# Weight staging that borrows half of the residual: one loan in two parts, the first given back early

## The diff under test

The two staging buffers in ACC are laid apart, so that buffer 2 lies in tiles 8 to 11 and buffer 3 in tiles 12 to 15. Buffer 2 takes pieces until piece 95 and is then given up: x for tiles 8 to 11 is fetched when its last store is done, behind the load of piece 99. From piece 96 on the pieces go through buffers 0, 1 and 3; x for tiles 12 to 15 comes back after the last piece, and VectorE waits for it ahead of the last four tiles, after attention. The pieces are also dealt out anew between the scatters.

```diff
--- before.py
+++ after.py
@@ -216,7 +216,7 @@
 
         XLATE = ACC[:, TT // 2:TT, :].rearrange("p t n -> p (t n)")
         STAGE = [WST[:, 3 * PART // 2 * j:3 * PART // 2 * (j + 1)] for j in range(2)] \
-            + [XLATE[:, 3 * PART // 2 * j:3 * PART // 2 * (j + 1)] for j in range(2)]
+            + [XLATE[:, 4 * D * j:4 * D * j + 3 * PART // 2] for j in range(2)]
         PF = [t[:, 0:PART] for t in STAGE]
         PH = [t[:, PART:3 * PART // 2].bitcast(bf16) for t in STAGE]
 
@@ -272,7 +272,7 @@
         dve_msum = sem("dve_msum"); dve_idx = sem("dve_idx"); dve_meta = sem("dve_meta"); pool_token = sem("pool_token")
         hi_cast = [sem(f"hi_cast{j}") for j in range(len(CASTS))]
         p_loaded = [sem(f"p_loaded{j}") for j in range(NSET)]
-        pool_lo = sem("pool_lo"); x_again = sem("x_again")
+        pool_lo = sem("pool_lo"); x_again = [sem(f"x_again{j}") for j in range(2)]
         lo_stored = [sem(f"lo_stored{j}") for j in range(NSET)]
 
         scattered = [sem(f"scattered{j}") for j in range(4)]
@@ -307,11 +307,15 @@
 
         COUNT = slice(SPARE.start, SPARE.start + 1)
 
-        PARTS_BEFORE = (70, 79, 88, 97, 117, 126, 132, 132, 132, 132, 132, 132)
+        PARTS_BEFORE = (70, 77, 84, 91, 102, 107, 112, 117, 126, 130, 132, 132)
         PARTS = [(e, q) for e in [E, E + 1] + list(range(E)) for q in range(NPART)]
 
+        LENT = 96
+        SET_OF = [n % NSET if n < LENT else (0, 1, 3)[(n - LENT) % 3] for n in range(len(PARTS))]
+        USES = [SET_OF[0:n].count(SET_OF[n]) for n in range(len(PARTS))]
+
         def parts_of(s):
-            return -(-(len(PARTS) - s) // NSET)
+            return SET_OF.count(s)
 
         block = ctx.enter_context(nc.Block())
 
@@ -343,9 +347,9 @@
 
             def part_in(n):
 
-                (e, q), s = PARTS[n], n % NSET
+                (e, q), s = PARTS[n], SET_OF[n]
                 if n >= NSET:
-                    eng.wait_ge(lo_stored[s], 16 * (n // NSET))
+                    eng.wait_ge(lo_stored[s], 16 * USES[n])
                 elif n == 2:
                     eng.wait_ge(dve_xn, TT)
                 if q == 0:
@@ -356,19 +360,32 @@
                 eng.dma_start(PH[s], w_parts[e, :, PART * q:PART * (q + 1)]).then_inc(p_loaded[s], 16)
 
             def part_out(n):
-                (e, q), s = PARTS[n], n % NSET
+                (e, q), s = PARTS[n], SET_OF[n]
                 eng.wait_ge(pool_lo, n + 1)
                 eng.dma_start(w_parts[e, :, WALL + PART * q:WALL + PART * (q + 1)], PH[s]).then_inc(lo_stored[s], 16)
 
-            for n in range(len(PARTS)):
+            def x_back(j):
+
+                eng.wait_ge(lo_stored[2 + j], 16 * parts_of(2 + j))
+                t = TT // 2 + TB * j
+                eng.dma_start(ACC[:, t:t + TB, :], x_in[P * t:P * (t + TB), :].rearrange("(t p) n -> p t n", p=P))\
+                   .then_inc(x_again[j], 16)
+
+            for n in range(LENT):
                 if n >= NSET - 1:
                     part_out(n - (NSET - 1))
                 part_in(n)
-            for n in range(len(PARTS) - (NSET - 1), len(PARTS)):
+            part_out(LENT - 3)
+            for n in range(LENT, len(PARTS)):
+                part_out(n - 2)
+                part_in(n)
+                if n == LENT + 3:
+                    x_back(0)
+            for n in range(len(PARTS) - 2, len(PARTS)):
                 part_out(n)
-            for s in range(NSET):
+            for s in (0, 1):
                 eng.wait_ge(lo_stored[s], 16 * parts_of(s))
-            eng.dma_start(ACC[:, TT // 2:TT, :], x_in[S // 2:S, :].rearrange("(t p) n -> p t n", p=P)).then_inc(x_again, 16)
+            x_back(1)
 
             eng.wait_ge(pe_qk, 2 * NB * NG * KC)
             for s in range(2):
@@ -488,8 +505,8 @@
                                            in_=xr, in_offset=None).then_inc(scattered[i % 4], 16)
 
             def low_half(n):
-                s = n % NSET
-                eng.wait_ge(p_loaded[s], 32 * (n // NSET + 1))
+                s = SET_OF[n]
+                eng.wait_ge(p_loaded[s], 32 * (USES[n] + 1))
                 eng.tensor_tensor(PH[s], PF[s], PH[s], ALU.subtract).then_inc(pool_lo, 1)
 
             n = 0
@@ -1226,7 +1243,7 @@
             def residual(i):
                 eng.wait_ge(pe_op, i + 1)
                 if i == TT // 2:
-                    eng.wait_ge(x_again, 16)
+                    eng.wait_ge(x_again[0], 16)
                 link(eng.scalar_tensor_tensor(out=ACC[:, i, :], in0=M0[:, 0:D], scalar=tg[:, 0:1], in1=ACC[:, i, :],
                                               op0=ALU.mult, op1=ALU.add))
                 link(eng.bn_stats(stats[:, :], ACC[:, i, :]))
@@ -1373,6 +1390,7 @@
             eng.wait_ge(pe_h2t, TT - TB)
             LAST = range(TT - TB, TT)
             eng.wait_ge(pe_op, TT)
+            eng.wait_ge(x_again[1], 16)
             for j, i in enumerate(LAST):
                 link(eng.scalar_tensor_tensor(out=ACC[:, i, :], in0=OPL[j], scalar=tg[:, 0:1], in1=ACC[:, i, :],
                                               op0=ALU.mult, op1=ALU.add))
```

## What the kernel has to compute

```python
x = x + tanh(g_xattn) * xattn(layernorm(x), ctx, ctx, w_q, w_k, w_v, w_o)
x = x + tanh(g_ffn) * ffn(layernorm(x), gate_w, gate_bias, Wg, Wu, Wd, Sg, Su, Sd)
# xattn: softmax(q k^T / 4) v, by head, then w_o
# ffn, per row: 8 of 64 experts chosen by sigmoid scores, by group; rw are their weights
#   sum over e of rw[e] * (silu(x Wg[e]^T) * (x Wu[e]^T)) Wd[e]^T  +  the shared expert, the same way
```

## The kernel as it stood

| | |
|---|---|
| median of three executions | 1279.03 us |
| the profiled execution | 1275.07 us |
| its span in the trace | 1273.5 us |
| TensorE (matmul) busy | 1053.8 us, 83% |
| VectorE busy | 781.4 us, 61% |
| ScalarE busy | 722.0 us, 57% |
| GpSimd busy | 498.7 us, 39% |
| chain that ended last | PE 29%, DMA 25%, DVE 13%, issue 10%, POOL 8% |

### One profiled run, no edit

One profiled execution on the slowest core, in us unless ns is written; L12 is line 12 of the kernel. 1 busy time (PEld: TensorE's weight loads), 2 busy tenths in 40 slices (PEclk: granted clock), 3 DMA queues, 4 the chain that ended last, 5 costly groups with the idle time before them and its releaser, 6 DMA issues.

```text
span 1273.5 us, 26335 instructions
## 1 busy us (share of the span) xinstructions
PE 1053.8 (83%) x7365; PEld 542.9 (43%) x7366; DVE 781.4 (61%) x2276; ACT 722.0 (57%) x1170; POOL 498.7 (39%) x509
## 2 busy tenths in 40 slices
PE   5777699999999999189975667799988999998954
PEld 2455111132222222022233435576766667766733
DVE  2859111179987897065755664566666666666646
ACT  3436499988898878268832222355555555555510
POOL 3024035555766656733320242144433344334410
PEclk9959799999999999689986778799999999999988
DMA  9999578888787787611160011377597656476478
GB/s 250 213 227 291 179 205 253 253 252 250 232 237 236 233 250 229 204 69 55 56 232 0 37 66 45 88 237 229 172 291 228 219 186 201 140 240 203 114 297 337
DMA packets 125030, 246.27 MB, mean 193 GB/s; under 512 B 15952, under 2 KB 79056, under 8 KB 122576
## 3 DMA queue, kind: packets, MB, share of 16 engines
q1 hardware_dynamic: 76864, 158.92, 39.9%
q0 software_dynamic: 22752, 61.07, 17.1%
q10 hardware_dynamic: 25344, 25.42, 7.3%
HBM read 201.59 MB, written 94.23 MB: 232 GB/s over the span
## 4 chain that ended last, share of the span: by engine, by line
PE 29%; DMA 25%; DVE 13%; issue 10%; POOL 8%; ACTq 4%; ACT 4%; SPq 3%; another core or an unknown queue 2%; DVEq 1%; POOLq 0%
PE SP L715 14%; DMA weight_parts<-WST 7%; DMA WST<-weight_parts 6%; PE M L715 6%; PE PVB L715 5%; POOL dispatch_rows L487 4%; POOL WST L493 3%; DMA ACC<-weight_parts 3%; DMA expert_rows<-QT 3%; DMA weight_parts<-ACC 2%; DMA KT<-expert_rows 2%; ACTq L670 2%; PE PVB L908 2%; ACTq L666 2%
## 5 line engine op out<-in xcount | busy, mean ns | idle before, releaser
L609 ACT ACTIVATE PR<-SP 128x1024 f32<-128x1024 f32 (+1 forms) x416 | 406.1, 1021 | 108.6 <-PE SP L715 103.4
L715 PE MATMUL SP<-KT,VA 128*128 (+1 forms) x1218 | 216.6, 319 | 71.9 <-ACT VA L626 41.7
L514 POOL DMA_INDIRECT expert_rows<-QT x168 | 161.1, 959 | 276.5 <-ACT QT L663 265.7
L715 PE MATMUL SP<-QT,KT 98*128 98x512 bf16 (+1 forms) x832 | 242.4, 391 | 13.5 <-issue 10.2
L715 PE MATMUL PVB<-PR,VA 128*32 128x512 f32 (+1 forms) x1664 | 225.6, 615 | 0.1
L487 POOL DMA_INDIRECT dispatch_rows<-SCR,IDX x128 | 125.0, 976 | 182.1 <-DVE IDX L1306 143.9
L715 PEld LDWEIGHTS SP<-KT,VA 128*128 128x128 bf16 (+1 forms) x1218 | 118.3, 101 | 120.0 <-issue 81.3
L715 PEld LDWEIGHTS SP<-QT,KT 98*128 98x128 bf16 (+1 forms) x832 | 54.0, 100 | 258.3 <-ACT PR L609 224.4
L653 ACT ACTIVATE VA<-SP 128x176 f32<-128x176 f32 x170 | 54.0, 318 | 191.2 <-PE SP L715 186.5
L715 PE MATMUL M<-KT,VA 88*128 x1008 | 143.7, 275 | 0.0
L1355 DVE TENSOR_TENSOR SP<-VA,SP 128x176 f32<-128x176 f32 x202 | 68.4, 344 | 111.4 <-ACT VA L653 102.3
(11 more groups left out here) (259 smaller groups left out, 1230.9 us busy)
## 6 DMA issues: line engine op xcount, KB each, us to landing
KT<-weight_parts SPq DMA_DIRECT2D x66, 608.0 KB, 4.9
VA<-dispatch_rows ACTq DMA_DIRECT2D x176, 141.0 KB, 2.7
WST<-in_w SPq DMA_DIRECT2D x66, 304.0 KB, 3.2
ACC<-in_w SPq DMA_DIRECT2D x66, 304.0 KB
weight_parts<-in_w POOLq DMA_DIRECT2D x4, 3952.0 KB, 52.9
WST<-weight_parts SPq DMA_DIRECT2D x66, 152.0 KB, 4.1
ACC<-weight_parts SPq DMA_DIRECT2D x66, 152.0 KB
weight_parts<-WST SPq DMA_DIRECT2D x66, 152.0 KB, 3.9
```

The source lines that it names most:

```text
L514: eng.indirect_dma_start(out=slabs, out_offset=bass.IndirectOffsetOnAxis(ap=DEST[j // 4][:, j % 4:j % 4 + 1], axis=0), in_=YB[j % 4], in_o ...
L609: eng.activation(PRv[0:r, n % 3, 2 * p:2 * p + 2, :], SP4[0:r, 1024 * p:1024 * p + 1024].rearrange("p (h q) -> p h q", h=2), ACT.Exp).then ...
L715: return eng.matmul(o, l, r, start=start, stop=stop, **kw)
```

## Measured

The kernel now needs 3.2% less time.

The changed kernel takes 1238.24 us, the median of four executions (1237.04 to 1243.54), against 1280.05 us (1278.06 to 1281.84): a ratio of 0.9682, with a 95% interval of 0.9648 to 0.9715. That is 41.8 us less.

What follows compares the result with a forecast made beforehand. The attention pipeline bounds the kernel, with one wait for x at query block 3; 1279.0 - 31.8 = 1247.2 us, perhaps a microsecond less for the clock. Predicted 1246 us, range 1239 to 1257 us.

Steps and rivals of the forecast that it cites:

- The main cause: Start of query block 3: x for tile 8 returns only after the last weight piece; early return removes TensorE's 31.8 us wait.
- perhaps a microsecond more: TensorE at block 3: extra gain beyond the 31.8 us, because it no longer restarts at a lowered clock.
- moves with it unchanged: Work after attention: shifts earlier with attention's end, itself unchanged, so the sum is 1279.0 - 31.8 = 1247.2 us.
- 3.2 us a piece: Weight pieces through three staging buffers: a 9.7 us buffer round gives 3.2 us each, against 2.4 us with four.
- 5.8 us each: Scatters among the 62 pieces after piece 70: pieces take 150 of 196 us, leaving about 5.8 us for each of eight.
- 572 us: End of the last weight piece after the change: about 422 + 36 x 3.2 + 6 x 5.8, slipping from 533 us.
- 583 us: Return of the last four tiles of x, needed only after attention, some 34 us before its last normalisation at 617 us.
- The rival: Last 36 pieces: no overlap, 9.7 us each, last tiles wait some 170 us, kernel about 1415 us; chance of slower 0.03.

## Review

### Why the prediction was right, and where it was off

**The main cause.** The forecast said that TensorE stood still for 31.8 us at the start of block 3 because x for tiles 8 to 11 came back only after the last weight piece, and that fetching it early takes the whole wait away. This is what happened. After the change x for these tiles lands at 441.6 us and is used at 497.9 us; VectorE no longer waits for it (38.1 us before), and TensorE's wait for that tile's normalised rows goes from 31.8 us to none. With the early fetch taken out again, and the buffers laid apart, three buffers from piece 96 on and most of the new order of pieces and scatters kept, the kernel took 1302.2 us instead of 1238.2 us, and the wait was back at 52.5 us. So the early return of x brings the gain; without it the layout, the three buffers and the new order left the kernel 24.6 us slower than before.

**What the wait cost was mis-sized.** The forecast took 31.8 us and "perhaps a microsecond more" for the clock. Between the output projections of tiles 8 and 9 the change saves 34.9 us. Of these 32.0 us lie ahead of the transpose of tile 8's normalised rows, where the wait was. The other 2.9 us lie behind it: the same stretch of the loop, from that transpose to the output projection of tile 9, takes 11.5 us before and 8.5 us after. The windows show why, in the kernel before (stretch; length; busy time of PE, PEld, DVE, ACT, POOL; granted clock; DMA share; GB/s):

```profile
515.00:547.00 32.00, 0.21 (x2) 0.17 (x2) 3.75 (x17) 1.07 (x2) 23.11 (x24) 0.56 0.63 194
...
546.83:558.29 11.46, 11.46 (x54) 3.13 (x55) 4.43 (x23) 6.79 (x8) 6.38 (x8) 0.73 0.24 92
```

and in the kernel after:

```profile
515.00:547.00 32.00, 31.81 (x190) 9.12 (x189) 28.23 (x78) 26.99 (x29) 19.55 (x18) 1.00 0.64 201
...
505.83:514.34 8.51, 8.51 (x56) 2.53 (x54) 3.91 (x15) 7.88 (x10) 3.28 (x3) 1.00 0.72 219
```

While TensorE stood, its granted clock fell to half (0.50 from 520 to 540 us, which is 1.2 of 2.4 GHz), and the work behind the wait then ran at a mean of 0.73, where the changed kernel has 1.00. The Trainium skill, "TensorE: Matmul & The Clock Gate", Part 1, says that the array idles at 1.2 GHz and that activity releases the throttle; the trace agrees, with 0.50 in the wait. A wait of TensorE thus costs its length and a slow start: about 3 us here, not one.

**That the rest "moves with it unchanged" did not hold to the microsecond.** The profiled pair differs by 38.0 us (the medians by 41.8 us), and the start times of the output projections divide them: 2.7 us before tile 0, in attention's first block and ahead of it; 6.3 us between tiles 0 and 8; 34.9 us between tiles 8 and 9; nothing more up to attention's end, which comes 43.7 us earlier in all; and 5.7 us lost again behind it. Of the 5.7 us, 2.9 us are lost in the first 170 us behind attention, where the same 649 matmuls take 173.4 for 170.5 us at a mean granted clock of 0.73 for 0.76, and 1.1 us in the last 184 matmuls, 68.6 for 67.5 us at 0.75 for 0.85; a trace of each can't show more than that loss and clock go together. The 2.7 us are not shown to belong to the change: before tile 0 all five kernels that were run do the same work in the same order, and tile 0 stands between 258.5 and 266.7 us, at 261.3 and 258.5 us in two kernels with the old layout and at 258.6, 259.1 and 266.7 us in the three with the new one.

The 6.3 us lie in blocks 1 and 2. The 2.6 us of them between tiles 0 and 4 are within the spread of the five traces there (117.1 to 123.0 us). From tile 4 to tile 8 it takes 124.1 us before and 124.0 us with the new order alone, but 120.4 us after the change, 116.9 us with the change but the old order, and 117.9 us with the change but x returned late. The kernels that turn to three buffers at piece 96 are the quick ones, and the two others had a clock of 0.91 from 440 to 460 us where these three had 1.00. One trace of each is thin, and how the buffers would reach TensorE was not tried: this stays open. What is shown of the gain is thus the 34.9 us; the rest of the 41.8 us is not accounted for. The kernel before alone spreads from 1272.5 to 1285.2 us over its executions.

**Three buffers cost about half of what the forecast reckoned.** It divided a round of 9.7 us by three, 3.2 us a piece against 2.4 us with four. With fewer transfers under way each was shorter: where pieces ran without scatters, a load took about 2.95 us with three buffers against about 4.1 us with four, a round 7.85 against 10.0 us, and so a piece 2.6 against 2.5 us. Over 30 pieces and four scatters in the same order the difference was 0.42 us a piece. The Trainium skill, "DMA: Bandwidth & Descriptors", Latency and other measured facts, says that a lighter load on HBM makes a transfer's fixed cost smaller; these loads agree in direction, with 2.95 for 4.1 us, but no run here separates that cost from transfers that queue behind one another.

**The scatters cost more than the forecast reckoned, and the two errors cancelled.** It divided what the pieces left over by eight scatters, 5.8 us each. But only six stand between piece 70 and the last piece in the kernel before, which makes 7.7 us each; and when the new order alone put two more ahead of x, x came 15.2 us later, 7.6 us each. With three buffers a scatter costs more still. In the changed kernel 28 pieces and five scatters take 122.7 us (447.4 to 570.1 us); at 2.6 us a piece that is about 9.9 us a scatter, nearly the whole 10.3 us for which its eight transfers hold GpSimd. Behind a scatter GpSimd found three loaded pieces in the kernel before and then waited 1.2 to 1.7 us for the next one; with three buffers in the changed kernel it found two and then waited 2.6 to 3.6 us. So the last 36 pieces took about 21 us less than forecast, and the ten scatters ahead of the last piece about 32 us more: the last piece was done at 582.8 us and not at 572 us. That the last four tiles of x came at 590.2 us, near the forecast 583 us, is luck. Neither error reached the end, since these tiles were taken up only 29 us later.

**What the forecast did not see: the new dealing is needed.** It took the order of pieces and scatters as given and priced only the scatters' time. With the early return of x and the old order the kernel took 1253.4 us, 24.3 us less than before but 15.1 us more than the whole change: tile 5's scatter, put behind 126 pieces, still held the row buffer that row block 9 needed; VectorE waited 10.2 us for it, TensorE 10.6 us for VectorE, and then came a slow start again. Before the change this wait was hidden, since x came later than that scatter. The new order by itself, with x still fetched at the end, made the kernel 10.0 us slower, because two more scatters then stood ahead of the last piece and of x (557.8 for 542.6 us). Of the two parts one hurts alone and helps with the other.

**The rival.** The way to the other side was that three buffers would not overlap at all, a piece would cost 9.7 us, and the last four tiles would wait some 170 us (by the forecast's own terms, x 11 us after a last piece at 800 us and wanted at 617 us, it would have been 194 us). Nothing of this appeared: a piece took 2.6 us, and nobody waited for these tiles.

### What to carry to other kernels

When a buffer is borrowed from data that must come back, find the first use of each part of it, and give back each part before its own first use; it is the last borrower's end that delays them all when they are returned together. When a long wait is taken away, look for the next one hidden behind it: here a scatter that kept a row buffer, visible only once x was early. The number of staging buffers can't be priced by dividing a round of the old kernel by it: here the round shrank from 10.0 to 7.85 us with fewer transfers in flight, while each interruption of the engine that empties the buffers cost more, about 9.9 for 7.7 us a scatter.

### What the runs showed of the hardware that had not been expected

A load of 152 KB of weight pieces, issued behind one of 304 KB, took 2.9 to 3.0 us from issue to landing with three staging buffers in turn and 3.5 to 4.1 us with four; the bytes moved fell only from 252 GB/s (520 to 550 us, four buffers) to 233 GB/s (525 to 558 us, three).

TensorE's restart after 31.8 us without work cost about 3 us more than the wait: the same stretch of the loop took 11.5 us at a mean granted clock of 0.73, where it took 8.5 us at 1.00.
